# Adding the filter shift per block on GpSimd and reordering the filter's even sums and splits on VectorE

**Profiler page.** How to read it: one execution, slowest core, us unless ns; L and a number is a source line. 1 busy time by engine, 2 the same in 40 slices (tenths; PEclk the granted TensorE clock), 3 DMA queues, 4 the chain that set the end, 5 groups by cost and what they waited for, 6 DMA issues and landing times. The chain is left out here.

```text
span 932.1 us, 12038 instructions
## 1 busy us (share of the span) xinstructions
PE 760.5 (82%) x3180; PEld 517.5 (56%) x3180; DVE 639.2 (69%) x1510; ACT 375.7 (40%) x867; POOL 315.1 (34%) x276
## 2 busy tenths in 40 slices
PE   6695869941995587786679687899899999999993
PEld 2353424410442376473445365655788888888882
DVE  4979479899889768475649875666563335656556
ACT  4564231021102153533320233522466666666665
POOL 0720003110221410012004541047777657346654
PEclk9798789985999699797989898999999999999997
DMA  8000000000002106100059906712788868778886
GB/s 297 0 1 0 17 1 0 1 0 0 0 11 80 34 5 193 51 1 0 0 164 414 411 21 258 327 59 100 227 251 265 260 167 263 228 217 250 243 233 207
DMA packets 79002, 122.50 MB, mean 131 GB/s; under 512 B 13112, under 2 KB 63352, under 8 KB 77658
## 3 DMA queue, kind: packets, MB, share of 16 engines
q1 hardware_dynamic: 46450, 75.40, 24.2%
q0 software_dynamic: 9216, 25.18, 8.9%
q10 hardware_dynamic: 23272, 21.15, 6.6%
HBM read 64.81 MB, written 56.89 MB: 131 GB/s over the span
## 5 line engine op out<-in xcount | busy, mean ns | idle before, releaser
L2105 PE MATMUL PS<-EW,ex_xgT 128*128 x632 | 163.7, 382 | 0.2 <-ACT ex_xgT L2176 0.2
L2393 DVE TENSOR_TENSOR IV<-IV,PS 128x128 f32<-128x128 f32 x158 | 45.3, 287 | 118.3 <-ACT IV L2182 117.2
L1952 POOL DMA_INDIRECT sorted<-X,ex_row x96 | 98.7, 1028 | 75.2 <-DVE ex_row L2270 46.2
L2105 PEld LDWEIGHTS PS<-EW,ex_xgT 128*128 128x128 f32 x632 | 108.3, 191 | 9.0 <-issue 0.6
L2118 PE MATMUL PS<-EW,IV 128*128 x316 | 94.0, 380 | 0.3 <-DVE IV L2399 0.3
L2176 ACT ACTIVATE ex_xgT<-PS 128x256 f32<-128x256 f32 x158 | 60.5, 383 | 74.0 <-ACT zeros L2188 68.1
L1960 POOL DMA_INDIRECT IV<-sorted,ex_row x64 | 62.6, 979 | 50.1 <-DMA sorted<-zeros 35.9
L2188 ACT ACTIVATE zeros<-PS 128x256 f32<-128x256 f32 x158 | 60.6, 383 | 24.9 <-PE PS L2118 24.0
L2118 PEld LDWEIGHTS PS<-EW,IV 128*128 128x128 f32 x316 | 59.8, 190 | 8.9 <-issue 0.8
L2090 PE MATMUL PS<-ident,ex_xg 128*128 128x128 f32 x316 | 60.8, 275 | 2.7 <-DMA ex_xg<-sorted 2.7
L437 POOL TENSOR_TENSOR X<-cv_sums 128x1024 f32<-128x1024 f32 x4 | 9.4, 2357 | 144.7 <-PE PS L757 129.9
(11 more groups left out here) (420 smaller groups left out, 1636.3 us busy)
## 6 DMA issues: line engine op xcount, KB each, us to landing
ex_xg<-sorted SPq DMA_DIRECT2D x158, 128.0 KB
sorted<-zeros ACTq DMA_DIRECT2D x158, 128.0 KB
sorted<-zeros SPq DMA_DIRECT2D x1, 12800.0 KB, 54.5
EW<-in_experts SPq DMA_DIRECT2D x8, 1536.0 KB, 21.6
sorted<-zeros SPq DMA_DIRECT2D x1, 8192.0 KB, 26.7
XT<-in_xT SPq DMA_DIRECT2D x4, 512.0 KB, 9.6
X<-in_x SPq DMA_DIRECT2D x4, 512.0 KB, 5.6
FW<-in_forward SPq DMA_DIRECT2D x1, 1536.0 KB, 12.5
```

The costliest lines, as they stand in the source:

```text
L1952: pool.indirect_dma_start(m.sorted[b][:, :], bass.IndirectOffsetOnAxis(ap=row[:, i, k:k + 1], axis=0), m.X[:, i, :], None).then_inc(spread ...
L2105: ins = t.matmul(m.PS[:, GB + j % 2, 0:D], XGT[:, j % 2, k, :], weights_of(j, k * D), start=k == 0, stop=k == KD - 1)
L2393: v.tensor_tensor(HG[:, j % 2, :], SG[:, j % 2, :], m.PS[:, 2 + j % 2, P:2 * P], ALU.mult).then_inc(h_ready, 1)
```

**Timings so far.**

| what | value |
|---|---|
| device time, median of 3 | 935.94 us |
| the profiled execution's own time | 933.86 us |
| its span | 932.1 us |
| VectorE busy in the span | 639.2 us (69%) |
| GpSimd busy in the span | 315.1 us (34%) |
| last `place` copy of `hyena_prepare` ends on VectorE | 97.87 us |
| first matmul of `hyena_convolve` starts | 100.00 us |

**Task.**

```python
def _hyena_filter(L, D, w1, b1, w2, b2, filt_bias, filt_decay):
    ...
    h = jnp.sin(FREQ * (pe @ w1.T + b1)) @ w2.T + b2
    ...
    h = h * decay + filt_bias[..., None]
    return h * (1.0 / L)

res = u @ w_in.T + b_in
res = _depthwise_conv3(res.transpose(0, 2, 1), conv_w, conv_b)
...
x, v = res[:, :-1], res[:, -1]
h = _hyena_filter(L, D, w1, b1, w2, b2, filt_bias, filt_decay)
for n in range(ORDER):
    y = irfft(rfft(v, n=2 * L) * rfft(h[n], n=2 * L), n=2 * L)[..., :L]
    v = y * x[:, n]
return v.transpose(0, 2, 1) @ w_out.T + b_out
```

**Change tried.** GpSimd adds the shift to each block of H as soon as VectorE has written that block, in eight instructions where there was one for all blocks. `start_evens` and the first two `even_sums` go from GpSimd to VectorE. In VectorE's order, `mix_evens` goes from behind chunk 1's `place` to behind chunk 0's, with `start_evens` ahead of it and the first `even_sums` behind it; the first `split` goes from behind chunk 2's `place` to behind chunk 1's; the second `even_sums` stands behind chunk 2's; the second `split` keeps its place behind chunk 3's.

```diff
@@ gpsimd
-                pool.wait_ge(filtered, BLOCKS)
                 pool.wait_ge(out_loaded, 48)
-                pool.tensor_tensor(H[:, :, :], H[:, :, :], shift[:, :].unsqueeze(1).to_broadcast([P, BLOCKS, 2 * D]),
-                                   ALU.add).then_inc(cv.h_ready, 1)
-                start_evens(pool, m, cv, 0)
-                for n in range(2):
-                    even_sums(pool, m, cv, n)
+                for i in range(BLOCKS):
+                    pool.wait_ge(filtered, i + 1)
+                    pool.tensor_tensor(H[:, i, :], H[:, i, :], shift[:, :], ALU.add).then_inc(cv.h_ready, 1)
@@ scalar
                     if c == 1:
-                        a.wait_ge(cv.h_ready, 1)
+                        a.wait_ge(cv.h_ready, BLOCKS)
                         scale_evens(a, m, cv, 0)
@@ vector
                     place(c)

+                    if c == 0:
+                        start_evens(v, m, cv, 0)
+                        mix_evens(v, m, cv, 0)
+                        even_sums(v, m, cv, 0)
                     if c == 1:
-                        mix_evens(v, m, cv, 0)
-                    if c in (2, 3):
-                        split(v, m, cv, c - 2)
+                        split(v, m, cv, 0)
+                    if c == 2:
+                        even_sums(v, m, cv, 1)
+                    if c == 3:
+                        split(v, m, cv, 1)
```

**Estimate beforehand.** VectorE was taken to set the pace from 28 to 98 us. Some 7 us ahead of the third tap plus 3.6 us behind it, about 10.5 us saved, gave 925.5 us, range 921.5 to 930.5.

**After the run.** The edit saved 1.3% of the run time.

| | before | after |
|---|---|---|
| device time, median | 934.02 us (4 runs) | 922.23 us (4 runs, 917.46 to 927.84) |
| the profiled execution's own time | 933.86 us | 920.65 us |
| its span | 932.1 us | 918.9 us |
| third chunk's first tap starts | 55.42 us | 47.80 us |
| last chunk's first tap starts | 89.73 us | 77.17 us |

The chunks are numbered 0 to 5: the third chunk is chunk 2, the last chunk 5. The ratio of after to before is 0.9871, with a 95% interval of 0.9839 to 0.9903: 12.0 us of 934.02. The two traces put it where the change acts. Up to the next stage's first matmul 12.55 us are gone, and the remaining 830 us agree within 0.65 us. In the four traces of the experiments that remainder took 829.0 to 830.3 us, so a difference of 2 or 3 us there tells nothing about the change.

The account below looks back on a forecast made before the run.

Parts of the forecast that it names:

- VectorE sets the pace and that its busy time hides waits: From 28 us to stage end at 98 us, VectorE is busy in all but some 7.5 us, much of it waiting.
- products which read PSUM aren't held by GpSimd: VectorE's products from PSUM, beside the block additions: not held up, 0.68 us beside a GpSimd addition.
- the strongest way to end slower: Blocks hold up the PSUM products, scaled evens come late, 3.8 us of additions fall outside the gap: 939.7 us; slower 0.02.
- chunk 0's taps would lose about 3 us instead of 8.5 and end near 36 us: VectorE's chunk 0 taps: some five blocks done by 28 us, so they end near 36 us instead of 41.
- the third chunk's tap would start some 7 us earlier, with the moved work in the gap ahead of it: Third chunk's tap, which waited 6.59 us for its centre: some 7 us earlier; 5.2 us of moved work fit the gap.
- 5.6 us would go behind that tap, less about 2 us of waiting for the last chunk's centre: VectorE behind third chunk's tap: loses 2.7 us mixes and 4.2 us holds, gains a 1.22 us even sum; 3.6 us net.
- The sum: Whole stage: 7 + 3.6, about 10.5 us saved, the next stage starting when this one ends; 925.5 us.

**Why the prediction was right, and which terms were off.**

The main cause of the measured gain is that GpSimd's addition of the filter shift no longer holds chunk 0's taps (the two additions of 128x2048 that VectorE makes for each chunk). As one instruction of 128x4096 it made a tap of 2.35 us take 10.82 us; as eight blocks the longest tap is 3.24 us. With that part alone, and everything else as before, the kernel took 921.07 us against 931.86 us (ratio 0.9889, 0.9870 to 0.9907), and the next stage began 9.81 us sooner, counted from the start of chunk 1's projection on TensorE, which no tap and no shift can delay. The whole change brings 12.64 us by the same measure. The new order with the addition left in one piece brings 3.43 us (ratio 0.9967, 0.9941 to 0.9993).

The small size is not enough by itself. With the new order and all eight blocks started only after VectorE's last product, the taps were as free, but the last block ended at 45.66 us in place of 36.2 and ScalarE waited 9.29 us for it (924.56 us in one run). The next stage then began only 2.18 us sooner than with one piece in the same order. The gain needs both: small pieces, and an early start. That the order adds anything to the blocks is read from single traces (12.64 for 9.81 us); the device times of the two kernels do not tell them apart (ratios 0.9871 and 0.9889, with overlapping intervals).

- **That VectorE sets the pace and that its busy time hides waits: right.** Its busy time fell by 10.3 us with four instructions more. The prediction named the wrong tap, though: it was chunk 0's second that took 10.82 us, at 30.25 us, while the first ran in 2.34 us. The longest time of a group does not say which member had it.
- **That products which read PSUM aren't held by GpSimd: right.** With five blocks added beside them, VectorE's eight products for the filter took 0.69 us each, as before. So the strongest way to end slower, blocks that hold these products, did not come about.
- **That chunk 0's taps would lose about 3 us instead of 8.5 and end near 36 us: mis-sized.** They lost 1.1 us and ended at 33.8 us. Five blocks were indeed done by 28.4 us, but about 3 us is what the three that remained would take if all went ahead of the taps. The engines took turns instead, so each tap waited for one block at most. With all eight blocks started only from 27.6 us on, the taps still ended at 34.2 us. The error cost the sum next to nothing: behind these taps VectorE stood idle 3.26 us for chunk 1's centre tap, then worked without a pause to the third chunk's tap, whose centre was there 2.1 us before its turn.
- **That the third chunk's tap would start some 7 us earlier, with the moved work in the gap ahead of it: right.** It started 7.62 us earlier, at 47.80 us, and VectorE ran without a pause from 37.08 us up to it. Its centre tap from ScalarE was ready at 45.67 us, 9.7 us sooner than before: 7.2 us from the taps, for which TensorE no longer idled 7.03 us, and the rest from TensorE's clock, with chunk 0's transposes in 1.91 instead of 3.68 us and the projection behind them in 7.03 instead of 7.93 us. The gap is where the reordering pays: with the starts, mixes and first sum put behind chunk 1 instead, the next stage began 5.3 us later, 1.4 us of which are chunk 3's transposes at the lower clock.
- **That 5.6 us would go behind that tap, less about 2 us of waiting for the last chunk's centre: the wait was mis-sized.** It was 0.65 us, so 4.94 us remained instead of 3.6. The prediction gives no row for its 2 us, but they fit a TensorE at the lower clock. From the end of chunk 3's taps to the last centre it is 14.1 us in the kernel before and 12.5 us after, mostly since chunk 3's transposes took 2.03 instead of 3.50 us, at a granted clock of 1.00 instead of 0.53. With the shift in one piece and the new order they took 3.40 us, and the wait was 2.21 us. TensorE had idled alike ahead of them, 3.2 us in both kernels with the new order. So these 1.3 us over the forecast are luck with the clock, seen in one trace; why it stayed up there is open.
- **The sum.** 7.62 + 4.94 us, and 10.3 us from the last chunk's tap to the next stage on both sides, give 12.55 us in the traces where 10.5 us were forecast. The next 830 us took the gain over unchanged. The time of 922.23 us lies 3.3 us under the forecast of 925.5 us, within its range of 921.5 to 930.5; 1.9 us of that is the kernel before, whose median was 935.94 us when the forecast was made and 934.02 us with one run more.

Not settled: how much of the order's share comes from taking the even sums off GpSimd and how much from the places they got. No run moved them without reordering. What is seen is that in the kernel before and in the run with the blocks alone, which left them on GpSimd, they made a product of 0.68 us take 2.85 us and a pair of taps 6.8 instead of 4.7 us. The prediction passed over a third hold of this kind: before, the two `start_evens` additions on GpSimd made chunk 1's taps take 3.36 and 3.24 us instead of 2.35. It cost no time there, since VectorE then waited 6.59 us for the next centre.

**What to carry to other kernels.**

Where two engines hold each other off for whole instructions, the size of the off-path engine's instruction is the stall of the one on the path: cut it into pieces no longer than you can afford to wait, even if the pieces take longer in all (eight blocks took 14.0 us from start to end against 10.9 us). Start the pieces early as well, under work that isn't held, since a later engine may wait for the last of them (the late start cost 7.0 us here, part of it TensorE's clock). And look at the longest duration of a group against its median: the waits between VectorE and GpSimd lay inside the instructions here and showed as busy time, not as idle time, so neither the list of waits nor a busy share named them.

**What the runs showed of the hardware that was not expected.**

GpSimd and VectorE took turns, one instruction each. With all eight blocks started only after VectorE's last product, so that they queued beside chunk 0's taps, GpSimd got one block in behind each of these taps and VectorE one tap behind each block. In that run the taps, and the three single blocks that overlap them, read so:

```profile
27.77 3.20 DVE L658 SCALAR_TENSOR_TENSOR pj_taps<-pj_padded,cols,pj_taps 128x2048 f32<-128x2048 f32 x1 [0.36 <-ACT pj_taps L638]
31.01 3.24 DVE L658 SCALAR_TENSOR_TENSOR pj_taps<-pj_padded,cols,pj_taps 128x2048 f32<-128x2048 f32 x1
...
27.56 1.26 POOL L546 TENSOR_TENSOR X<-X,pj_shift 128x512 f32<-128x512 f32 x1 [26.52 <-DVE X L683]
28.78 3.31 POOL L546 TENSOR_TENSOR X<-X,pj_shift 128x512 f32<-128x512 f32 x1
32.06 3.34 POOL L546 TENSOR_TENSOR X<-X,pj_shift 128x512 f32<-128x512 f32 x1
```

Each tap took 3.2 us, 0.9 us over its undisturbed 2.35, and a block that met a tap 3.3 us against 1.26 us. Neither engine got two instructions through while the other waited. The kernel before shows the same turns between chunk 1's taps and the two `start_evens` additions of 128x512 on GpSimd (taps of 3.36 and 3.24 us). That such turns hold for other operations was not tried.

TensorE's clock did not fall alike after the same idle time. Ahead of chunk 3's transposes TensorE stood idle for 3.19 us with the whole change and for 3.20 us with the same order and the shift in one piece; the granted clock over the transposes was 1.00 in the first trace and 0.57 in the second (2.03 and 3.40 us). What made the difference was not looked into.
